# Seventeen of 39 expert tiles taken out of the last phase and put beside the last batch's out-projection and router; the last half's softmax denominators inverted straight from PSUM

## The chip, the core and the metric

The kernel runs on one core of a Trainium2 chip. A core has a matrix engine (TensorE, PE in the profile, with its weight loads as PEld), a vector engine (VectorE, DVE), an activation engine (ScalarE, ACT), a general engine (GpSimd, POOL) and a queue engine (SyncE, SP) that mostly issues DMAs. Each works through its own list of instructions in order; between engines they wait on semaphores. The metric is device microseconds (us) from start to end of one execution, median of several; lower is better.

## What is computed

The input is 4 sequences of 1024 token ids. Cut to what matters:

```
h   = conv_of_one_hot(ids)                        # 3 taps: three gathered table rows of 128 added
x   = layernorm(h)
q, k, v, t = heads(x @ W_qkv)                     # 8 heads of 64
out1 = softmax(q k^T / 8) @ v                     # 1024 keys
out2 = normalised exp(-|i-j|/e) @ t               # no softmax: two scans along the sequence
h   = h + concat(out1, out2) @ W_out + b_out
x   = layernorm(h)                                # router and experts
e   = argmax(x @ Ws + bs);  p = max softmax
h   = h + p * (gelu(x @ W1[e] + b1[e]) @ W2[e] + b2[e])     # 8 experts, hidden size 512
```

All arithmetic of the expert network is float32. A token goes to one expert, so the tokens are sorted by expert before it.

## The kernel before, in words

**Attention.** `phase_attention` holds four batches of four pairs of heads, 16 pairs `u` in all, each of 16 steps (two halves of 512 queries, eight key tiles `kt`). A step is four passes of scores on PE (`qk`, L863 to L869), an exponential on ACT (L639, `probs`), and the product with `v` on PE (`pv`, L899, into `values`). The softmax denominators are the sums of `probs` over the keys: the first two key tiles of a half are added by VectorE (L734), the six others by GpSimd (L614, `psum_keys`), then PE adds over partitions with a matmul by ones (`den`, L922). The sum lies the wrong way for a reciprocal, so SP turns it through DRAM: to `den_by_query`, reciprocal on VectorE (L738), to `den_inverse_rows` and back broadcast to `den`, and GpSimd multiplies (`norm`, L605, into `o_heads`). `probs` is a ring of five (`RING`), so the exponential of a step waits until both `pv` and the sum of five steps before are done.

**The order.** `timetable()` gives each job a number (its time in steps), and each engine's list is the jobs sorted by that number. Work of other batches (gather, layernorm, router) is put between the steps this way. One step is about 2.6 us in the last pairs.

**After attention.** The last batch's out-projection (`out`, L974: 512 tokens by four pairs of heads, twice) is the end of `phase_attention`. `phase_router` follows: layernorm, logits, choice of expert and position of each token for the last batch; then the table of 39 tiles (which expert, which row of the sorted tokens comes first), on VectorE; pad rows written by SP; GpSimd scatters the 1024 last rows to `sorted_rows` in DRAM by eight indirect DMAs (L1053). The eight experts' weights come in at its start (`expert_weights`, L1035). The scatters of batches 0 to 2 (L581) are in attention's lists, the third's behind its last sum.

**Experts.** `phase_experts` runs 39 tiles of 128 rows in a pipeline: SP loads rows (L1216, `xs`), PE transposes them (L1317), ACT copies them out of PSUM (L1259), PE makes the hidden layer (L1326), ACT applies Gelu (L1268), PE makes the output (L1336), VectorE adds the bias, scales and adds `h` (L1298, L1304) and copies the weights of a later tile (L1288), GpSimd takes the row ids (L1233) and scatters the result to `out` (L1243). The phases are blocks of their own; at a block's end all engines meet (`UNCONDITIONAL_BRANCH`), and GpSimd waits there until its scatters have landed.

## Time and profile before

| | us |
|---|---|
| median of 3 runs | 942.64 (937.64 to 942.81) |
| the profiled execution | 936.92, its span 935.2 |
| PE busy | 839.3 |
| POOL busy | 682.1 |
| DVE busy | 577.1 |
| ACT busy | 449.5 |

The span runs from the first to the last instruction in the trace. The page cuts it into 40 slices of 23.4 us and gives each engine a digit for its busy tenths; PEclk is the clock that was granted to TensorE, in tenths of its full 2.4 GHz. The clock has two levels, so a value between is a mixture over the slice. The timeline gives, for each group of instructions, start, duration, engine, line, what is written from what, how many, and in brackets how long the engine had been idle and who ended it.

### The profile page before, as it was taken

The numbers are of one execution on the slowest core, as the hardware profiler recorded it, in microseconds if no ns is written. First come the engines' busy times: TensorE is split into PE (matmuls) and PEld (weight loads), VectorE is DVE, ScalarE is ACT, GpSimd is POOL, SyncE is SP. The second block draws the span as 40 slices with busy tenths as digits, with TensorE's granted clock in tenths as the row PEclk, the third lists the DMA queues.
The fourth block names the chain that finished last, engine by engine and source line by source line (L and its number), as shares of the span: only waits on it lengthen the run. The fifth ranks groups of instructions, "written<-read, shape, count | busy, mean of one in ns | idle before, by whom it ended". The sixth has DMA issues, their size and how long they took to land. (4 is left out here: it accounts for less than half of the span.)

```text
span 935.2 us, 16758 instructions
## 1 busy us (share of the span) xinstructions
PE 839.3 (90%) x6064; PEld 497.8 (53%) x6064; DVE 577.1 (62%) x819; ACT 449.5 (48%) x713; POOL 682.1 (73%) x441
## 2 busy tenths in 40 slices
PE   0589999999999999899999998999999999419996
PEld 0245554545564545455645454556554645319996
DVE  1566668666557786666666866565578651244664
ACT  0344555544446565353456653444475443205663
POOL 4628889878877997688968865887687778234775
PEclk9879999999999999999999998999999999658998
DMA  5200111100001111002001000010000001453331
GB/s 171 73 1 2 30 29 46 29 14 12 13 13 30 34 32 28 13 12 59 13 2 24 12 14 1 13 59 12 13 13 14 20 15 30 164 193 91 90 88 33
DMA packets 57852, 36.45 MB, mean 39 GB/s; under 512 B 41260, under 2 KB 48808, under 8 KB 57777
## 3 DMA queue, kind: packets, MB, share of 16 engines
q1 hardware_dynamic: 52944, 22.83, 10.1%
q0 software_dynamic: 4832, 12.63, 4.2%
q8 instruction: 46, 0.75, 0.4%
q14 instruction: 30, 0.24, 0.1%
HBM read 27.00 MB, written 8.10 MB: 38 GB/s over the span
## 5 line engine op out<-in xcount | busy, mean ns | idle before, releaser
L614 POOL TENSOR_TENSOR psum_keys<-psum_keys,probs 128x1024 f32<-128x1024 f32 x192 | 462.0, 2406 | 131.6 <-ACT probs L639 114.7
L717 DVE TENSOR_REDUCE mx<-max_scores 128x2 f32<-128x1024 f32 x252 | 308.2, 1223 | 199.6 <-PE max_scores L886 198.6
L639 ACT ACTIVATE probs<-scores 128x1024 f32<-128x1024 f32 x256 | 249.5, 1025 | 219.5 <-PE scores L869 219.4
L899 PE MATMUL values<-probs,v 128*64 128x512 f32 x1024 | 242.5, 594 | 0.0
L899 PEld LDWEIGHTS values<-probs,v 128*64 128x64 f32 x1024 | 70.0, 137 | 114.4 <-issue 106.0
L886 PE MATMUL max_scores<-k_hi,q_hi 64*128 64x512 f32 x504 | 118.7, 463 | 11.3 <-DVE mx L717 9.9
L886 PEld LDWEIGHTS max_scores<-k_hi,q_hi 64*128 64x128 f32 x504 | 51.0, 196 | 118.9 <-issue 81.6
L869 PE MATMUL scores<-max_rows,ones_rows 64*128 64x512 f32 x512 | 104.2, 396 | 0.0
L867 PE MATMUL scores<-q_hi,k_lo 64*128 64x512 f32 x512 | 103.7, 395 | 0.0
L865 PE MATMUL scores<-q_lo,k_hi 64*128 64x512 f32 x512 | 103.6, 395 | 0.0
L863 PE MATMUL scores<-q_hi,k_hi 64*128 64x512 f32 x512 | 103.4, 396 | 0.0
L906 PE MATMUL misc<-x,w_qk 128*64 128x512 f32 x248 | 67.4, 622 | 0.6
L1243 POOL DMA_INDIRECT out<-row_out,row_id x39 | 48.2, 1237 | 18.3 <-issue 14.9
L605 POOL TENSOR_TENSOR o_heads<-o_out,den 128x512 f32<-128x512 f32 x32 | 47.5, 1484 | 19.3 <-DMA den<-den_inverse_rows 19.2
L1268 ACT ACTIVATE hid<-scores,w_tile 128x128 f32<-128x128 f32 x156 | 44.6, 369 | 31.7 <-PE scores L1326 31.7
L734 DVE TENSOR_TENSOR psum_keys<-probs 128x1024 f32<-128x1024 f32 x32 | 56.1, 1754 | 4.9 <-ACT probs L639 4.7
L869 PEld LDWEIGHTS scores<-max_rows,ones_rows 64*128 64x128 f32 x512 | 50.6, 187 | 9.8
L867 PEld LDWEIGHTS scores<-q_hi,k_lo 64*128 64x128 f32 x512 | 50.3, 188 | 9.8
L865 PEld LDWEIGHTS scores<-q_lo,k_hi 64*128 64x128 f32 x512 | 50.1, 188 | 10.0
L863 PEld LDWEIGHTS scores<-q_hi,k_hi 64*128 64x128 f32 x512 | 50.0, 189 | 7.9 <-issue 2.4
L693 ACT ACTIVATE den<-misc 128x512 f32<-128x512 f32 x32 | 19.2, 599 | 69.1 <-PE misc L922 69.1
L550 POOL DMA_INDIRECT rows<-table,idx x32 | 34.5, 1078 | 20.5 <-DVE token_rows L745 10.2
(169 smaller groups left out, 908.4 us busy)
## 6 DMA issues: line engine op xcount, KB each, us to landing
den<-den_inverse_rows SPq DMA_DIRECT2D x64, 128.0 KB, 2.9
xs<-sorted_rows SPq DMA_DIRECT2D x39, 129.0 KB, 2.1
expert_weights<-experts SPq DMA_DIRECT2D x8, 578.0 KB, 7.7
max_rows<-neg_max SPq DMA_DIRECT2D x128, 1.0 KB
sorted_rows<-pad_row_s SPq DMA_DIRECT2D x9, 129.0 KB, 2.3
den_by_query<-den SPq DMA_DIRECT2D x64, 2.0 KB
den_inverse_rows<-den_by_query SPq DMA_DIRECT2D x64, 2.0 KB, 2.0
out<-row_out,row_id POOLq DMA_INDIRECT x39, 2.6
```

The lines of the kernel that those rows point to most:

```text
L614: nc.gpsimd.tensor_tensor(ps[half][:], ps[half][:], pr[:, g % RING, :], ALU.add).then_inc(key_sums, 1)
L639: nc.scalar.activation(pr[:, g % RING, :], s_ps[g % 2][:], ACT.Exp, scale=SCALE).then_inc(exp_done, 1)
L717: nc.vector.tensor_reduce(mx2[:, t, :, kt], max_tile(STEPS * u + 2 * t + kt), AX.X, ALU.max).then_inc(red_done, 1)
L734: nc.vector.tensor_tensor(ps[part][:], pr[:, (g - 1) % RING, :], pr[:, g % RING, :], ALU.add).then_inc(first_sums, 1)
L863: nc.tensor.matmul(dst, kh[p][r, keys], qh[p][r, cols(half)], start=True, stop=False)
L865: nc.tensor.matmul(dst, kh[p][r, keys], ql[p][r, cols(half)], start=False, stop=False)
L867: nc.tensor.matmul(dst, kl[p][r, keys], qh[p][r, cols(half)], start=False, stop=False)
L869: last = nc.tensor.matmul(dst, onr[r, :], mr[half][r, :], start=False, stop=True)
L886: last = nc.tensor.matmul(max_tile(n)[:, a, :], queries(qh[p], t)[r, :], kh[p][r, cols(kt)], start=True, stop=True)
L899: last = nc.tensor.matmul(o_ps[r, :], vb[p][:, kt, r], pr[:, g % RING, cols(a)], start=(kt == 0), stop=(kt == TPB - 1))
L906: last = nc.tensor.matmul(place(e)[r, :], w[:, r], xf[:, cols(part)], start=True, stop=True)
L1243: nc.gpsimd.indirect_dma_start(out.rearrange("b t d -> (b t) d"), bass.IndirectOffsetOnAxis(rid[r][:].bitcast(U32), 0), ro[r][:], None, bo ...
```

## The change

`phase_router` and `phase_experts` are gone as phases; what they did is in `phase_attention`, in the same lists by number.

- The first three batches have 3072 tokens. However these fall on eight experts, at least 17 tiles are full (`EARLY`). Behind the count of the third batch (`cn`, 0), GpSimd computes the table of these 17; they read only rows of batches 0 to 2. A second table, of 22 tiles, is computed when the last batch is counted (`cn`, 1).
- For that the router of the third batch is set some 20 steps earlier (second entry of `ROUTER`), its scatters too; the weights of the experts come during attention, in memory that the gathered rows used.
- Tile work begins behind the last scores: transposes of tiles 0 and 1 and the hidden layer of tile 0 stand ahead of the last `pv`; then the parts of the last batch's out-projection and router alternate with tiles, one router step per tile.
- Both tables are made on GpSimd, by 30 and by 27 small operations in a chain, where VectorE made the one table by 18.
- Last half of the last pair (`LAST_HALF`): the last two key tiles' `probs` are not added on GpSimd but enter the `den` matmul themselves (`DIRECT`), and VectorE takes the reciprocal from PSUM and multiplies, a quarter at a time, in place of ACT copies, the way through DRAM and GpSimd's `norm`.
- The copies of weights have a ring of 3 (4 before); Gelu tiles and the last router's square root and exponential now alternate on ACT.

The core of the diff:

```diff
+LAST_HALF, DIRECT = (NPAIR - 1, 1), 2
+X_RING, W_RING = 8, 3
+TAIL = STEPS * NPAIR + 2
...
-            if kt > 1:
+            if kt > 1 and ((u, half) != LAST_HALF or kt < TPB - DIRECT):
                 pool.append((g + 1.5, ("sum", u, half, kt)))
...
         for x, half in ((8, 0), (16, 1)):
+            if (u, half) == LAST_HALF:
+                pe.append((TAIL - 0.55, ("den", u, half)))
+                dve.append((TAIL - 0.2, ("norm", u, half)))
+                continue
...
+    for e, u in enumerate((9, 10, 11, 12, 13, 5, 6, 7)):
+        sp.append((STEPS * u + 9.0, ("w", e)))
+    for t in range(SLOT_TILES):
+        x = TAIL + t
+        sp.append((TAIL - 11.8 + 0.45 * t if t < X_RING else max(x - X_RING + 1.0, TAIL + 9 if t >= EARLY else 0), ("load", t)))
...
+                    elif kind == "norm":
+                        dve.wait_ge(misc_full, MISC_FULL["den", u, part])
+                        dve.wait_ge(pv_done, STEPS * NPAIR)
...
+                        for t in range(QUAD):
+                            tile = slice(t * P, (t + 1) * P)
+                            nc.vector.reciprocal(oc[part][:, tile], place(("den", u, part))[:, tile]).then_inc(last_rcp, 1)
+                            dve.wait_ge(last_rcp, t + 1)
+                            nc.vector.tensor_tensor(ov[:, u % PAIRS, part * HALF + t * P:part * HALF + (t + 1) * P], o_ps[:, tile], oc[part][:, tile],
+                                                    ALU.mult).then_inc(last_norm, 1)
...
+                    if kind == "load":
+                        n, r = part_of(u), u % X_RING
+                        if u in (0, EARLY):
+                            sp.wait_ge(tables_done, n + 1)
...
+                        elif u == EARLY:
+                            sp.wait_ge(pad_out, 16 * (1 + EXPERTS))
+                            sp.wait_ge(scattered[1], 16 * TPB * (BATCH - SPLIT))
...
+                        else:
+                            sp.wait_ge(y_ready, u + 1 - X_RING)
+                            sp.wait_ge(id_done, u + 1 - X_RING)
```

TensorE at the end of attention. Before: a product with the scan result (`from_both`), the last `pv`, the denominators, the whole out-projection, and only after two meetings of all engines the router:

```order
L961 MATMUL misc<-m,from_both 64x128 x8
L899 MATMUL values<-probs,v 64x512 x8
L922 MATMUL misc<-psum_keys,ones_v 64x512 x2
L974 MATMUL scores<-w_out_softmax,o_heads 64x128 x64
L490 UNCONDITIONAL_BRANCH
L1067 UNCONDITIONAL_BRANCH
L1074 MATMUL ps_x<-ident_f,token_rows 128x128 x8
L1078 MATMUL ps_l<-w_router,xt 128x8 x8
```

After, the same place (L1287 transposes a tile's rows, L1296 is its hidden layer, L1305 its output, L1328 the out-projection):

```order
L1315 MATMUL misc<-m,from_both 64x128 x8
L1208 MATMUL values<-probs,v 64x512 x4
L1287 MATMUL max_scores<-ident_f,x_and_w_qk 128x128 x2
L1296 MATMUL scores<-x_turned,w_tile 128x128 x4
L1208 MATMUL values<-probs,v 64x512 x4
L1238 MATMUL scores<-psum_keys,ones_v 64x512 x2
L1238 MATMUL scores<-probs,ones_v 64x512 x4
L1328 MATMUL misc<-w_out_softmax,o_heads 64x128 x32
L1287 MATMUL max_scores<-ident_f,x_and_w_qk 128x128
L1296 MATMUL scores<-x_turned,w_tile 128x128 x4
L1305 MATMUL scores<-w_tile,hid 128x128 x4
L1328 MATMUL misc<-w_out_softmax,o_heads 64x128 x32
```

Tile 0's transposes and hidden layer have come in ahead of the second half of the last `pv`, and tile 1's hidden layer with tile 0's output between the halves of the out-projection.

GpSimd in the last quarter of attention (pair 14, second half), after: the table's operations are followed by this (L847 is the sum of `probs`, L789 the scatters of the third batch, L838 `norm`, L471 and on the rest of the first table):

```order
L437 TENSOR_SCALAR ntile<-base 128x8
L438 TENSOR_TENSOR tiles_taken<-tiles_taken,ntile 128x8
L847 TENSOR_TENSOR psum_keys<-psum_keys,probs 128x1024 x2
L789 DMA sorted_rows<-token_rows,slot 38016x258 x2
L847 TENSOR_TENSOR psum_keys<-psum_keys,probs 128x1024
L789 DMA sorted_rows<-token_rows,slot 38016x258 x2
L847 TENSOR_TENSOR psum_keys<-psum_keys,probs 128x1024 x2
L789 DMA sorted_rows<-token_rows,slot 38016x258 x2
L847 TENSOR_TENSOR psum_keys<-psum_keys,probs 128x1024
L838 TENSOR_TENSOR o_heads<-o_out,den 128x512
L789 DMA sorted_rows<-token_rows,slot 38016x258 x2
L471 TENSOR_TENSOR cmp<-cmp,shift 128x136
```

Before, only the six sums and the `norm` stood here; the eight scatters followed the last sum of all.

GpSimd behind the last batch's count. Before, the eight scatters follow the meeting of the engines at once, the tables being VectorE's:

```order
L1045 UNCONDITIONAL_BRANCH
L1048 MEMSET be 128x8 x2
L1053 DMA sorted_rows<-token_rows,slot 38016x258 x8
L1030 UNCONDITIONAL_BRANCH
L1220 UNCONDITIONAL_BRANCH
```

After, 27 operations of the second table stand ahead of them, of which the last four are here (L814 scatters a finished tile to `out`, L808 takes a tile's row ids):

```order
L474 TENSOR_TENSOR low<-low,row 128x22
L475 TENSOR_SCALAR row<-small,be 128x22
L476 TENSOR_TENSOR low<-row,low 128x22
L477 CAST tile_first_row<-low 128x22
L789 DMA sorted_rows<-token_rows,slot 38016x258 x2
L814 DMA out<-row_out,row_id 4096x128
L789 DMA sorted_rows<-token_rows,slot 38016x258 x6
L808 TENSOR_TENSOR row_id<-x_and_w_qk,none 128x1
```

The last batch's scatters now follow the whole table on this engine, and the row ids of tile 8 follow the scatters.

## Rows read from the trace of the kernel before

**Rows 1.** The page: busy tenths of PE in 40 slices, and its granted clock.

```profile
PE   0589999999999999899999998999999999419996
PEclk9879999999999999999999998999999999658998
```

**Rows 2.** Busy time of each engine in stretches around the end of attention.

```profile
765.00:788.00 23.00, 23.00 (x182) 12.04 (x180) 4.09 (x9) 10.09 (x12) 19.22 (x9) 1.00 0.12 25
788.00:841.00 53.00, 18.05 (x176) 15.11 (x174) 16.09 (x66) 6.99 (x11) 19.85 (x23) 0.64 0.47 164
841.00:930.00 89.00, 83.92 (x663) 78.64 (x662) 52.04 (x114) 52.91 (x196) 55.12 (x77) 0.94 0.29 80
```

**Rows 3.** Timeline of PE and DVE, last `pv` to the last addition to `h`.

```profile
784.49 3.60 PE L899 MATMUL values<-probs,v 128*64 128x512 f32 x16
789.17 1.08 PE L922 MATMUL misc<-psum_keys,ones_v 128*64 128x512 f32 x4 [1.07 <-POOL psum_keys L614]
790.30 3.71 PE L974 MATMUL scores<-w_out_softmax,o_heads 128*64 128x128 f32 x64
802.12 5.83 PE L974 MATMUL scores<-w_out_softmax,o_heads 128*64 128x128 f32 x64 [8.11 <-POOL o_heads L605]
808.00 0.69 DVE L815 TENSOR_TENSOR token_rows<-token_rows,scores 128x512 f32<-128x512 f32 x1 [13.25 <-PE scores L974]
```

**Rows 4.** Timeline of the router phase of the last batch.

```profile
808.97 1.28 ACT L259 ACT_TABLE_LOAD   x1 [18.04 <-PEq L490]
824.47 1.01 POOL L1053 DMA_INDIRECT sorted_rows<-token_rows,slot  x1 [15.35 <-DVE slot L350]
824.59 0.17 DVE L1117 COPY cnt<-ps_r 128x8 f32<-128x8 f32 x1 [0.40 <-PE ps_r L1084]
833.66 0.96 POOL L1053 DMA_INDIRECT sorted_rows<-token_rows,slot  x1 [0.30 <-issue]
```

**Rows 5.** DMA issues on the page: KB each, us from issue to landing.

```profile
xs<-sorted_rows SPq DMA_DIRECT2D x39, 129.0 KB, 2.1
expert_weights<-experts SPq DMA_DIRECT2D x8, 578.0 KB, 7.7
...
sorted_rows<-token_rows,slot POOLq DMA_INDIRECT x32, 2.9
```

**Rows 6.** Timeline of the tiles: a transpose early in the stream, one of Gelu, the last transpose, the last output.

```profile
855.51 0.27 PE L1317 MATMUL ps_xs<-ident_f,xs 128*128 128x128 f32 x1
856.72 1.14 ACT L1268 ACTIVATE hid<-scores,w_tile 128x128 f32<-128x128 f32 x4 [0.58 <-PE scores L1326]
921.94 0.27 PE L1317 MATMUL ps_xs<-ident_f,xs 128*128 128x128 f32 x1
922.94 1.06 PE L1336 MATMUL scores<-w_tile,hid 128*128 128x128 f32 x8
926.63 1.16 PE L1336 MATMUL scores<-w_tile,hid 128*128 128x128 f32 x8 [0.34 <-ACT hid L1268]
```

**Rows 7.** GpSimd alone from the end of a `norm` (pair 14) to its last sum of all.

```profile
728.25:789.02 60.77, 45.72 (x22) 1.00 0.07 15
```

**Rows 8.** Timeline: small GpSimd operations in a chain, and its last six sums.

```profile
687.24 0.20 POOL L271 TENSOR_TENSOR rs<-rs 128x8 f32<-128x8 f32 x1
687.52 0.21 POOL L272 TENSOR_TENSOR rs<-rs 128x8 f32<-128x8 f32 x1
774.11 14.91 POOL L614 TENSOR_TENSOR psum_keys<-psum_keys,probs 128x1024 f32<-128x1024 f32 x6 [0.42 <-ACT probs L639]
```

**Rows 9.** Timeline: router steps of an earlier batch at the full clock.

```profile
721.85 0.66 PE L936 MATMUL misc<-ident_f,token_rows 128*128 128x128 f32 x4
745.79 1.05 PE L944 MATMUL misc<-w_router,x_router 128*64 128x8 f32 x32
```

**Rows 10.** Timeline of DVE: one instruction beside GpSimd's sums, and without them.

```profile
756.74 2.05 DVE L332 TENSOR_TENSOR onehot_b<-prio,first 128x64 bf16<-128x64 f32 x1
822.07 0.22 DVE L332 TENSOR_TENSOR onehot_b<-prio,first 128x64 bf16<-128x64 f32 x1
```

More of the change, by code:

```diff
@@ new lines, in timetable @@
+        for x, half in ((6.9, 0), (14.9, 1)) if b < LAST else ((1.5, 0), (2.5, 1)):
+            pe.append((after + x, ("out", b, half)))
+            dve.append((after + x + (0.6 if b < LAST else 0.4 + 0.05 * half), ("out", b, half)))
+        when = ROUTER[min(max(b - (BATCH - 3), 0), 2)]
+        for half in range(2):
+            dve.append((after + when["stats"][half], ("rstats", b, half)))
+            pe.append((after + when["rt"][half], ("rt", b, half)))
+            act.append((after + when["rt"][half] + 0.3, ("rt", b, half)))
@@ new lines, in timetable @@
+        dve.append((after + when["var"], ("rvar", b)))
+        act.append((after + when["var"] + (0.41 if b < LAST else 0.55), ("rsqrt", b)))
+        dve.append((after + when["root"], ("rroot", b)))
+        (pool if b < LAST else dve).append((after + when["scale"], ("rscale", b)))
+        for t in range(TPB):
+            if b < LAST:
+                act.append((after + when["xn"] + (t // 2 if b < SPLIT - 1 else t // 4) * 2 + 0.01 * t, ("rxn", b, t)))
+            else:
+                (act if t < QUAD else dve).append((after + when["xn"] + 0.01 * (t % QUAD), ("rxn", b, t)))
@@ new lines, in timetable @@
+        pe.append((after + when["lg"], ("lg", b)))
+        dve.append((after + when["lg"] + 0.3, ("lg", b)))
+        for i in range(3):
+            dve.append((after + when["choose"][i], ("choose", b, i)))
+        act.append((after + when["choose"][0] + (0.9 if b < LAST else 0.1), ("rex", b)))
+        pe.append((after + when["rk"], ("rk", b)))
+        dve.append((after + when["rk"] + (0.3 if b < LAST else 0.2), ("rk", b)))
+        for i in range(2):
+            dve.append((after + when["place"][i], ("place", b, i)))
@@ new lines, in timetable @@
+        for i in range(QUAD):
+            pool.append((after + when["scatter"] + (1.5 if b < LAST else 0.01) * i, ("scatter", b, i)))
+    for n, (x, y, table) in enumerate(((STAGE * LAST + 39.7, 0.5, (41.1, 50.0)), (STAGE * BATCH + 8.4, 0.2, (8.75, 8.8)))):
+        pe.append((x, ("cn", n)))
+        dve.append((x + y, ("cn", n)))
+        pool.append((STAGE * (LAST + n) + table[0] - 0.1, ("sort", n)))
+        for i in range(2):
+            pool.append((STAGE * (LAST + n) + table[i], ("table", n, i)))
@@ L165, in counted @@
     return {e: n + 1 for n, e in enumerate(e for e in order if e[0] in kinds)}
[L168 removed]
+MISC_FULL = counted(PE_ORDER, ("q", "k", "v", "den", "xt", "tp", "out", "rt", "lg", "rk", "cn"))
 COPIED = counted(ACT_ORDER, ("v", "den", "rt"))
@@ L184, in home @@
         return "scores", 1, half
-    if kind == "out" and u == LAST:
-        return "scores", 0, half
+    if kind == "den" and (u, half) == LAST_HALF:
+        return "scores", 1, 1
     return "bank", 0, 0
@@ L276, in norm_scale_pool @@
     nc.gpsimd.tensor_tensor(rs[:, 7, :], rs[:, 0, :], rs[:, 6, :], ALU.mult).then_inc(scale_ready, 1)
-def norm_rows(nc, act, dst, src, rs, scale_ready, xn_ready, b, tiles=TPB):
-    act.wait_ge(scale_ready, b + 1)
-    for t in range(tiles):
-        nc.scalar.activation(dst[:, t, :], src[:, t, :], ACT.Identity, bias=rs[:, 7, t:t + 1], scale=rs[:, 6, t:t + 1]).then_inc(xn_ready, 1)
 def route_tiles(c, sb):
@@ L376, in add, with phase_attention @@
         self.n += k
-def phase_attention(nc, c, ids, table, wqk, wv, wt_t, wo, wsr, small, ident, inv_sums, b_out, row_ids, xd, di):
+def phase_attention(nc, c, ids, table, wqk, wv, wt_t, wo, wsr, small, ident, inv_sums, b_out, row_ids, xd, experts, pad_row, out, di):
     with ExitStack() as ctx:
@@ L541, in _, with link @@
             def _(pool):
+                def link(ins):
+                    ins.then_inc(steps.sem, 1)
+                    steps.add(1)
+                    pool.wait_ge(steps.sem, steps.n)
+                last_token = pool.alloc_register("last_token")
+                pool.reg_mov(last_token, TOKENS - 1)
                 pool.wait_ge(ids_in, 16)
```

723 lines of the change are left out of this document (331 added, 392 removed).

## The prediction, made before the changed kernel ran

> **What bounds the kernel now.** The busy slices come first: PE is at 9 tenths through attention, falls to 4 and 1, and is at 9 again, and the granted clock falls with it [rows 1]. So there are three stages. Attention is TensorE's until 788 [rows 2]. From 788 to 841 PE is busy for 18.05 of 53 us at a granted clock of 0.64, so it stands mostly still, and half of what it does is at 1.2 GHz. From 841 it is busy again (83.92 of 89 us). The timeline says what the hole is: the last half's denominators go through DRAM, and the second half of the out-projection waits 8.11 us for them; it then takes 5.83 us where the first half took 3.71, for the same 64 matmuls, so the clock had gone to its lower level in the wait [rows 3]. The router follows with nothing beside it, from 808.7 to the count at 824.6; then eight scatters from 824.47 to 834.6 [rows 4], their landing and the first tile's load. The tiles are PE-bound: 32 transposes from 855.51 to 921.94 are 66.43 us, 2.076 us a tile, of which the transpose takes 0.27 and the hidden layer and the output some 1.06 each [rows 6]. From the last transpose to the end of the span are 935.2 - 921.94 = 13.3 us.
>
> So the change can take at most the hole of 53 us, and it has 17 tiles, 17 x 2.076 = 35.3 us, to put in it. What it does get is decided by when tile 17, the first that needs the last batch, may start. I work out that moment on the old trace's axis.
>
> **Attention itself.** Removed from GpSimd: two sums of 14.91/6 = 2.48 us. Added ahead of its last sum: the first table, 30 operations, each 0.28 us after the one before [rows 8], 8.5 us; and the third batch's eight scatters, 1.31 us from one to the next (833.66 - 824.47 over seven gaps) [rows 4], 10.5 us. Net 19.0 - 5.0 = 14.0 us. GpSimd is idle for 60.77 - 45.72 = 15.05 us in that stretch [rows 7], so it ends about when it did. But it is late in the middle: by the ring of five, an exponential waits for the sum five steps before, and the insertions come in a lump. Following the two lists from sum to sum I get exponentials up to 1.6 us late. Bounds: 0 (all inside the idle time) and 5 (the ring gives nothing). I take 1.5. The weights' eight loads of 578 KB, 7.7 us each to landing [rows 5], lie in attention too; nobody waits for them there, and the row transfers behind them are issued about three steps ahead. I take 0; the price if that cover is gone stands under the rivals.
>
> **From the last scores to the out-projection's end.** The last `pv` ended at 788.1. Ahead of its second half stand now two transposes (0.54), ACT's copy (about 0.7 with the wait) and four matmuls (1.06): 2.3 us. With the 1.5: 791.9. Denominators: three sources in place of one, 3 x 1.08 = 3.2 us [rows 3], and no wait for GpSimd, whose last of four sums is done: 795.1. First half of the out-projection 3.7: 798.8. A transpose, tile 1's hidden layer, tile 0's output, 2.4: 801.2. Second half at the full clock, 3.7: 804.9, against 807.95. The reciprocal of 128x128 from PSUM has no row; with the multiplication I bound four of them from below by four times 0.6 us, twice a copy of that size on ACT or DVE, and from above by four times 1.5. Either way the first quarter is ready before 801.2 and the rest inside the 3.7 of matmuls, so it costs nothing. What goes there are ACT's copies, the DRAM path and the 8.11 us wait; what is late next is PE itself.
>
> **The last batch's router.** It took 15.9 us alone, from the addition's end (808.7) to the count (824.59). Now each link is at the full clock but queued behind a tile's work on its engine. In the new lists, from the second half's end: addition and statistics 2.2 (0.69, 0.8, 0.64); tile 1's addition and a copy of weights 1.8; table load and root 1.6 [rows 4]; scale 1.5; normalised rows 1.65; then on ACT the table load back and tile 3's Gelu, 1.28 + 1.14 [rows 4, 6], and its output 1.06, ahead of the transposes; twice 0.66 and a 0.6 copy, 2.5 [rows 9]; tile 5's hidden layer and tile 4's output 2.4; logits 1.05 [rows 9]; a weight copy and the choice 3.2; tile 5's addition and copy, PE's count and its copy 2.4. Sum 23.8, so the count is copied at 828.7. If no link waited for a tile it would be about 14; if each waited a full tile, ten times 2.1 more than 14, 35.
>
> The table loads are where the Trainium skill sees more than the trace. The row has 1.28 us [rows 4]. By the skill ("ScalarE: Activation LUTs", What ACT_TABLE_LOAD costs) every switch is about 2.66 us, as a drain of 1.38 comes with the load. Four loads on the path would by that make the time 5.5 us longer than I forecast.
>
> **The last scatters.** GpSimd makes the second table first: 27 operations and a row id, 28 x 0.28 = 7.8 us: 836.5. (The row's operations have 8 columns, some here up to 176; if all of these cost what a 1024-column sum costs by the column, 0.43 us more, five of them add 2.) Then eight scatters with one tile's result between, 9 x 1.31 = 11.8: 848.3. The last was issued 1.3 before that and lands 2.9 after issue [rows 5]: 849.9. Tile 17's load, 0.5 to issue and 2.1 to land [rows 5]: 852.5. The pad rows go out on SP meanwhile and are done. Until then PE has tiles 0 to 16. Its own work, from 804.9 with 15 more outputs and the router's 3.6, would be through at about 840, so it waits: the row ids of tile 8 stand behind the scatters, the load of tile 16 behind those, and PE stands for some 7 us before the transposes of 16 and 17.
>
> **The rest.** Tile 17's transpose at 852.5; 21 transposes later, 43.6 us, the last; and 13.3 us: 909.4. A wait of 8.11 us had put the clock down in attention's end [rows 3], so I take 2 us for matmuls at 1.2 GHz after this one (0 to 4; the first five tiles after 841 lost about 4). Span 911.5: 23.7 us less than 935.2. The ring of 3 for the weights costs nothing: a copy is issued behind the addition of the tile three before in both versions, so its wait is met when it gets there. The profiled execution's own time, 936.92, would become 913.2. The median of the three runs is 5.7 above that execution, and two of the four times known are near 937; halfway, the forecast is **916 us** against 942.64.
>
> **Rivals.** (a) *The tail becomes PE-bound.* If links of the router do not queue behind tiles and the count comes 12 us or more earlier, tile 17 is there when PE wants it. PE then works from 804.9 through 38 tiles (78.9) and the router's matmuls (3.6): 887.4, and the end of the last tile, 7.4: 894.8, a time of 896 to 902. For it: no long wait is among the links. Against: lists in fixed order, where one late Gelu holds ACT, PE and DVE in turn.
> (b) *The chain is longer.* One DVE instruction took 2.05 us beside GpSimd's sums and 0.22 without [rows 10]. If the router's and table's small steps lose that way beside tiles, or the order costs the full 35, the count comes about 11 us later: 927. The skill speaks for this one: the "GPSIMD Engine Reference" (Specifications) has GpSimd's memory interfaces shared with VectorE and contended by VectorE instructions with two SBUF inputs. The trace agrees with it in the pair of rows; the long GpSimd operations that did it there are absent in the tail.
> (c) *Early tiles do not run early.* If tile 0 is held (its table, its weights, the memory it takes over) until the last batch is placed, 17 tiles are hidden by nothing and only the denominators' wait and the phases' meetings go: 8 + 4 us, 930 to 938. Against: all that it waits for is done by pair 15 in the lists.
> (d) *Slower.* Attention loses more than the tail gains. The place: the weights' loads on SP's queue beside the rows of maxima that `qk` waits for. One load that PE must sit out costs up to its 7.7 us [rows 5], eight of them 62, a time near 975. It turns the sign from 23.7 / 8 = 3 us of standing still per load. Against: about three steps, 8 us, of lead.
>
> **How the numbers follow.** Forecast's own case (tile 17 held by the scatters, 904 to 921): 0.58. (a) 0.18, (b) 0.14, (c) 0.07, (d) 0.03. A measurement of this kernel tells about 1%, 9.4 us, from no change, so the limit is 933.2. Faster by more: the forecast, (a), nearly all of (b) and half of (c), 0.92; within 1%: rest of (c) and a little of (d), 0.05; slower 0.03. The range holds the own case with its bounds, most of (a) and most of (b): 899 to 928.
>
> **What would show it.** Tile outputs between the out-projection's halves, the second at about 3.7 us. Exponentials of the last pair no more than 2 us apart from before. The count copied 24 us after the out-projection; the last scatter about 20 after that. A wait of PE before the transposes of tiles 16 and 17, ended by `sorted_rows`' load; and 2.08 us per tile afterwards. If that wait is missing, (a) was right. If PE stands still inside attention behind the weights' loads, (d). If the router's links are spread over more than 30 us, (b).

## The result and the profile after

The changed kernel takes 927.44 us (median of four runs, 927.03 to 930.28) against 940.14 (four runs, 935.82 to 942.81). The ratio is 0.9876, 95% interval 0.9826 to 0.9925: 12.7 us faster, where 26.6 were forecast. The profiled execution took 927.03, with a span of 925.2 where the forecast had 911.5.

The page's slices show where the hole of before [rows 1] went. PE dips only to 6 and 7 tenths, the clock to 7.

```profile
PE   0489999999999999999999999999999987976894
POOL 4628889878877998778968777688666889337873
PEclk9979999999999999999999999999999999979798
```

Attention first. Windows of the changed kernel (busy us of each engine, in brackets the instructions, then the granted clock, the DMA share and GB/s): the last pair; the router with tiles between its links; the tiles after it; PE's wait.

```profile
745.00:790.00 45.00, 36.87 (x226) 17.94 (x224) 20.87 (x14) 18.18 (x20) 41.81 (x29) 0.96 0.21 54
807.20:832.00 24.80, 18.87 (x145) 17.34 (x145) 13.57 (x52) 16.28 (x42) 6.98 (x10) 0.79 0.14 41
832.00:848.30 16.30, 15.37 (x151) 14.40 (x151) 10.31 (x24) 9.07 (x35) 12.89 (x31) 1.00 0.29 95
848.30:860.00 11.70, 0.05 (x1) 0.00 (x0) 1.50 (x4) 0.34 (x2) 9.52 (x11) 0.64 0.31 102
```

In the last pair GpSimd is busy 41.81 of 45 us and PE 36.87: GpSimd is the bound there. Its timeline shows the third batch's scatters between the sums, and behind them an exponential that waits for a sum (in brackets the idle time and what ended it). Two such waits stand for five, 7.8 us together:

```profile
753.99 0.97 POOL L789 DMA_INDIRECT sorted_rows<-token_rows,slot  x1 [0.30 <-issue]
754.98 2.37 POOL L847 TENSOR_TENSOR psum_keys<-psum_keys,probs 128x1024 f32<-128x1024 f32 x1
757.29 1.28 POOL L838 TENSOR_TENSOR o_heads<-o_out,den 128x512 f32<-128x512 f32 x1
758.73 1.00 POOL L789 DMA_INDIRECT sorted_rows<-token_rows,slot  x1 [0.17 <-issue]
...
766.70 1.03 ACT L873 ACTIVATE probs<-scores 128x1024 f32<-128x1024 f32 x1 [1.55 <-POOL psum_keys L847]
...
777.56 1.02 ACT L873 ACTIVATE probs<-scores 128x1024 f32<-128x1024 f32 x1 [2.25 <-POOL psum_keys L847]
...
787.93 1.96 ACT L873 ACTIVATE probs<-scores 128x1024 f32<-128x1024 f32 x2 [1.96 <-PE scores L1178]
```

The last pair of exponentials starts at 787.93, in before at 782.60: 5.3 later. To see where, I number the 256 exponentials (16 to a pair of heads, 64 to a batch) and take differences of their starts in the timeline, with the two kernels that matter most below:

| kernel | 0 to 112 | 112 to 208 | 208 to 240 | 240 to 254 | sum |
|---|---|---|---|---|---|
| before | 310.8 | 292.3 | 87.4 | 34.4 | 724.9 |
| changed | 311.1 | 284.3 | 93.7 | 40.8 | 729.9 |
| before, choice split | 310.1 | 284.8 | 87.4 | 32.2 | 714.6 |
| changed, scatters after | 311.2 | 284.8 | 92.3 | 30.5 | 718.8 |

The change loses 6.3 + 6.4 us in the last three pairs, and gains 8.0 in batches 1 and 2, where I had looked for nothing. Each row is one execution, and small differences in it say little: the first column, in which no experiment changes anything, lies between 310.0 and 311.3 in all fourteen kernels, and 240 to 254 takes 41.7 to 42.6 in the seven others that leave that pair as it is in the changed kernel. The loss in pair 13 has its row: ScalarE stands 4.19 us for GpSimd's scale ahead of the third batch's rows, which the new list enters four steps earlier than the old one did (25.45 for 29.45), and an exponential is behind it.

```profile
681.45 0.20 POOL L324 TENSOR_TENSOR rs<-rs 128x8 f32<-128x8 f32 x1
681.69 1.65 ACT L890 ACTIVATE token_rows<-token_rows,rs 128x128 f32<-128x128 f32 x4 [4.19 <-POOL rs L324]
683.72 1.00 ACT L873 ACTIVATE probs<-scores 128x1024 f32<-128x1024 f32 x1
```

The tail, in the timeline of the changed kernel. The wait of 8.11 us for the denominators [rows 3] is gone: a reciprocal of 128x128 from PSUM takes 0.96, its multiplication 0.29, and the out-projection's second half 3.71 at the full clock instead of 5.83. The count is copied at 831.78 [rows 4 had 824.59]. From there GpSimd makes the second table until 844.45, and the scatters, whose slots were there at 833.79, begin at 845.01.

```profile
803.48 3.71 PE L1328 MATMUL misc<-w_out_softmax,o_heads 128*64 128x128 f32 x64
...
831.78 0.16 DVE L1088 COPY cnt<-misc 128x8 f32<-128x8 f32 x1
...
832.14 0.19 POOL L418 TENSOR_SCALAR ntile<-cnt 128x8 f32<-128x8 f32 x1 [0.36 <-DVE cnt L1088]
...
833.62 0.17 DVE L410 SCALAR_TENSOR_TENSOR slot<-first,t 128x8 int32<-128x8 f32 x1
...
840.64 0.76 DVE L1099 COPY w_tile<-weights_of_experts 128x1156 f32 x1 [0.39 <-issue]
...
840.74 0.89 POOL L445 TENSOR_TENSOR fold<-cmp 128x88 f32<-128x88 f32 x1
...
844.24 0.21 POOL L477 CAST tile_first_row<-low 128x22 int32<-128x22 f32 x1
...
845.01 1.47 POOL L789 DMA_INDIRECT sorted_rows<-token_rows,slot  x1 [0.55 <-issue]
...
856.43 0.96 POOL L789 DMA_INDIRECT sorted_rows<-token_rows,slot  x1 [0.30 <-issue]
857.42 0.20 POOL L808 TENSOR_TENSOR row_id<-x_and_w_qk,none 128x1 int32<-128x1 int32 x1
...
860.09 0.47 PE L1287 MATMUL max_scores<-ident_f,x_and_w_qk 128*128 128x128 f32 x1 [11.74 <-DMA x_and_w_qk<-sorted_rows]
```

The transposes of tiles 16, 17 and 18 start at 860.09, 863.77 and 866.41. The first two are at the lower clock, at least in part: they take 0.47 and 0.42 us, the third 0.27. The last starts at 906.55, 20 tiles after 866.41, 2.007 us a tile where it was 2.076 [rows 6]. After the last result's scatter is issued, the span goes on for 11.5 us:

```profile
core 0 of [0], span 925.2 us
...
913.70 0.98 POOL L814 DMA_INDIRECT out<-row_out,row_id  x1 [0.52 <-issue]
```

In before it was 5.9, from this row of the same view to 935.2:

```profile
929.29 0.97 POOL L1243 DMA_INDIRECT out<-row_out,row_id  x1 [0.45 <-issue]
```

### The profile page after: what moved, and what is told of

Its sections match the earlier page's. It is cut to its first block, busy times and chain, and to the rows that moved or that the text cites. A ratio compares the mean times of both kernels' runs of the same rounds, so it can differ in the third digit from the quotient of the medians.

```text
span 925.2 us, 16676 instructions
## 1 busy us (share of the span) xinstructions
PE 835.9 (90%) x6107; PEld 488.1 (53%) x6107; DVE 591.0 (64%) x808; ACT 450.8 (49%) x714; POOL 694.9 (75%) x498
## 4 chain that ended last, share of the span: by engine, by line
PE 66%; DVE 11%; POOL 10%; issue 7%; DMA 3%; ACT 1%; SPq 1%; DVEq 0%; POOLq 0%; ACTq 0%
PE values L1208 18%; PE max_scores L1195 8%; PE misc L1215 5%; PE scores L1172 5%; PE scores L1176 5%; PE scores L1178 5%; PE scores L1174 5%; DVE mx L967 4%; POOL psum_keys L847 3%; PE misc L1328 3%; PE misc L1224 3%; PE misc L1238 3%; DVE psum_keys L984 2%; POOL out L814 2%; PE scores L1305 2%
## 5 line engine op out<-in xcount | busy, mean ns | idle before, releaser
L847 POOL TENSOR_TENSOR psum_keys<-psum_keys,probs 128x1024 f32<-128x1024 f32 x190 | 458.3, 2412 | 121.5 <-ACT probs L873 104.8
L1195 PE MATMUL max_scores<-k_hi,q_hi 64*128 64x512 f32 x504 | 117.4, 462 | 15.6 <-DVE mx L967 14.8
L1176 PE MATMUL scores<-q_hi,k_lo 64*128 64x512 f32 x512 | 101.4, 392 | 0.0
L1174 PE MATMUL scores<-q_lo,k_hi 64*128 64x512 f32 x512 | 101.4, 392 | 0.0
L1178 PE MATMUL scores<-max_rows,ones_rows 64*128 64x512 f32 x512 | 101.2, 391 | 0.0
L814 POOL DMA_INDIRECT out<-row_out,row_id x39 | 45.5, 1168 | 41.6 <-DVE row_out L1111 29.7
L1215 PE MATMUL misc<-x_and_w_qk 128*64 128x512 f32 x248 | 67.3, 621 | 0.5
L984 DVE TENSOR_TENSOR psum_keys<-probs 128x1024 f32<-128x1024 f32 x32 | 60.4, 1888 | 10.8 <-ACT probs L873 10.7
L838 POOL TENSOR_TENSOR o_heads<-o_out,den 128x512 f32<-128x512 f32 x31 | 45.1, 1453 | 15.2 <-DMA den<-den_inverse_rows 15.2
L1176 PEld LDWEIGHTS scores<-q_hi,k_lo 64*128 64x128 f32 x512 | 48.6, 186 | 11.2
L1174 PEld LDWEIGHTS scores<-q_lo,k_hi 64*128 64x128 f32 x512 | 48.6, 186 | 10.4
L751 POOL DMA_INDIRECT weights_of_experts<-table,idx x32 | 34.8, 1089 | 20.8 <-DVE token_rows L1006 10.7
L1296 PE MATMUL scores<-x_turned,w_tile 128*128 128x128 f32 x312 | 46.0, 294 | 3.9 <-ACT x_turned L903 3.5
```

The source lines that it names most:

```text
L814: nc.gpsimd.indirect_dma_start(out.rearrange("b t d -> (b t) d"), bass.IndirectOffsetOnAxis(rid[r][:].bitcast(U32), 0), ro_t[r], None, bou ...
L847: nc.gpsimd.tensor_tensor(ps[half][:], ps[half][:], pr[:, g % RING, :], ALU.add).then_inc(key_sums, 1)
L984: nc.vector.tensor_tensor(ps[part][:], pr[:, (g - 1) % RING, :], pr[:, g % RING, :], ALU.add).then_inc(first_sums, 1)
L1174: nc.tensor.matmul(dst, kh[p][r, keys], ql[p][r, cols(half)], start=False, stop=False)
L1176: nc.tensor.matmul(dst, kl[p][r, keys], qh[p][r, cols(half)], start=False, stop=False)
L1178: last = nc.tensor.matmul(dst, onr[r, :], mr[half][r, :], start=False, stop=True)
```

## The experiments

Twelve kernels ran, in four lots, each beside the kernel before on the same chip, whose median was 938.45 in the first lot, then 940.54, 939.49 and 938.0. The changed kernel's 927.44 is from an earlier lot, so differences to it under 2 us say little.

### The second table on VectorE

```diff
-        pool.append((STAGE * (LAST + n) + table[0] - 0.1, ("sort", n)))
+        where = pool if n == 0 else dve
+        where.append((STAGE * (LAST + n) + table[0] - 0.1 * (n == 0), ("sort", n)))
         for i in range(2):
-            pool.append((STAGE * (LAST + n) + table[i], ("table", n, i)))
+            where.append((STAGE * (LAST + n) + table[i], ("table", n, i)))
```

> The changed kernel with one thing moved: the second table (24 to 27 small operations that give the late tiles their expert and first row) is made on VectorE instead of GpSimd. Theory A, the late tiles wait for GpSimd's list: the last batch's scatters start when the slots are there, 833.9 instead of 845.0, the last ends at 846.2, the row id of tile 8 follows, and the loads of tiles 16 and 17 land at about 849 instead of 860. PE's wait of 11.7 us shrinks to under 3, and the time goes from 927 to 915 to 917. Theory B, VectorE pays instead: its weight copies for the tiles stand behind the table's 6 us (25 operations of 0.25), PE starves for them between 834 and 842 as long as it waited afterwards, and the time stays at 922 to 927.

Measured: 919.59 us, ratio 0.9797 (0.9756 to 0.9838). PE's wait for `sorted_rows` is gone. Scatters start 0.28 us after the slots are there; the table's operations take 0.16 to 0.45 on VectorE. But its weight copies do stand behind them, and PE shows it: a copy starts at 841.44, behind table operations, and the hidden layer that needs it comes 3.14 us late. In this kernel's windows before and during the table PE is at 17.37 of 24 and 8.75 of 12, at a clock of 0.73 and 0.53.

```profile
812.00:836.00 24.00, 17.37 (x150) 15.78 (x149) 11.66 (x43) 13.77 (x37) 7.16 (x10) 0.73 0.16 47
836.00:848.00 12.00, 8.75 (x43) 8.01 (x43) 9.21 (x33) 2.91 (x11) 9.43 (x9) 0.53 0.60 184
848.00:860.00 12.00, 11.94 (x103) 11.35 (x103) 7.74 (x19) 7.78 (x30) 10.36 (x16) 1.00 0.40 110
```

```profile
841.44 0.76 DVE L1107 COPY w_tile<-weights_of_experts 128x1156 f32 x1 [1.13 <-issue]
...
842.31 2.05 PE L1304 MATMUL scores<-x_turned,w_tile 128*128 128x128 f32 x8 [3.14 <-issue]
```

So A's wait was real, and 7.9 of 11.7 us came off the time. B's mechanism is there too; that it accounts for all of the third that is missing is an inference.

### Four sums on VectorE

```diff
+ON_VECTOR = ((14, 1, 5), (15, 0, 3), (15, 0, 5), (15, 1, 3))
...
-                pool.append((g + 1.5, ("sum", u, half, kt)))
+                (dve if (u, half, kt) in ON_VECTOR else pool).append((g + 1.5, ("sum", u, half, kt)))
```

> The changed kernel with four of GpSimd's sums over key tiles given to VectorE: one in pair 14, two in the first half of pair 15, one in its second half. Theory A, GpSimd's list sets the last pair's exponentials (they start 5.3 us later than before): 4 x 2.6 us less on GpSimd, the last exponential comes back by 4 to 5 us, the time goes from 927 to 922 or 923. Theory B, sums of both engines at once slow each other (one VectorE sum took 3.41 us at 749.42 beside a GpSimd sum, the quickest 1.22): the last exponential comes back by less than 1.5 us and the time stays within 2 us. Theory C: the end isn't held by attention at all but by what follows, since PE stands for 11.7 us later on: everything after the out-projection moves up with it, so a gain in attention should come through whole; if it does not, the later wait has another cause than the scatters.

Measured: 924.22, ratio 0.9855 (0.9809 to 0.9900). Attention took 726.0 us by the table's measure against 729.9: 3.9, where A had 4 to 5, and only 2.3 of that lie in pair 15 (38.5 for 40.8). So it is nearer A than B. It is not more, and not because the sums slow each other (they took 1.22 and 1.23 here): VectorE now waits 6.21 us for a GpSimd sum, and its maxima, the row transfer and PE are behind that.

```profile
763.02 1.22 DVE L984 TENSOR_TENSOR psum_keys<-psum_keys,probs 128x1024 f32<-128x1024 f32 x1 [6.21 <-POOL psum_keys L848]
...
769.50 0.80 PE L1184 MATMUL scores<-max_rows,ones_rows 64*128 64x512 f32 x2 [5.19 <-DMA max_rows<-neg_max]
```

### The denominators' part alone, in the kernel before

```diff
+            if (u, half) == LAST_HALF:
+                pe.append((s0 + x + 3.5, ("den", u, half)))
+                dve.append((s0 + x + 3.7, ("norm", u, half)))
+                continue
             act.append((s0 + x + 1.55, ("o", u, half)))
```

> The kernel before with one part of the change alone: the last half's denominators come from three matmuls per head, with two sums fewer on GpSimd, and VectorE inverts them from PSUM; everything else as before, no early tiles. Theory A, this part is worth the wait of 8.11 us and the second half at the full clock (5.83 to 3.7): the time goes from 940 to 930 to 932, and of the changed kernel's 12.7 us only 2 to 5 are left for the 17 early tiles. Theory B, the part is worth little by itself, as PE's wait only changes its name (four reciprocals with nothing beside them): 936 to 940.

Measured: 937.94, ratio 0.9990 (0.9963 to 1.0017). Theory A fell: by the interval the part brings at most 3.5 us. The two halves now run as 7.16 us without a pause, but the next phase begins only when GpSimd is through. GpSimd has the third batch's scatters to issue there, and its drain at the block's end takes 4.64 us more:

```profile
798.35 7.16 PE L1000 MATMUL scores<-w_out_softmax,o_heads 128*64 128x128 f32 x128
...
804.48 0.96 POOL L587 DMA_INDIRECT sorted_rows<-token_rows,slot  x1 [0.30 <-issue]
...
812.46 0.15 POOL L1074 MEMSET be<- 128x8 f32 x2 [7.02 <-POOLq L496]
```

In this profile the way from the last exponentials to the router's first instruction is 4.4 us shorter than in before (22.0 for 26.4), so something of the wait did go. But attention is 6.6 us longer (731.4 by the table's measure). 3.4 of that lie in 112 to 208, which the edit does not touch, and 3.7 in 240 to 254, where a VectorE instruction of 128x8 took 2.25 us beside a GpSimd sum (0.17 in the trace of before) and the maxima behind it were late. Whether attention is longer in this kernel as a rule or only in this execution, one profile does not show; by the median the part brings nothing.

### The row id of tile 8 first

```diff
-        pool.append((x - 1 + 0.7, ("ids", t)))
+        pool.append((TAIL + 6.5 + 0.01 * t if t in (X_RING - 1, X_RING) else x - 1 + 0.7, ("ids", t)))
```

> The changed kernel with GpSimd's row ids of tiles 7 and 8 ahead of the second table instead of behind it and behind the scatters, so that tile 16, which needs no row of the last batch, can be loaded early. Theory A: tile 16 runs at 849 instead of 860, which takes one tile at the lower clock (3.7 us) from behind the scatters; tile 17 starts at 860, and the time goes from 927 to 923 or 924. Theory B: the row id isn't what holds tile 16's load (a pad row's transfer or another wait does): no difference.

Measured: 926.73, ratio 0.9871 (0.9826 to 0.9915). Tile 16 did run early, at 851.24, and PE's wait shrank to 8.72 us. But now tile 17 is the one after the wait, at 862.32, and takes the lower clock (tile 18 at 866.01, where it had been 866.41); the table begins 1.0 us later, mostly because the count is later (copied at 832.70 for 831.78) and a little behind the two row ids. So neither theory holds whole. The row id did hold tile 16's load; moving that one tile across the wait is worth nearly nothing, as the slow tile behind it only changes its number.

### The choice split, alone, in the kernel before

```diff
-            dve.append((after + 51.4, ("choose", b)))
-            act.append((after + 52.3, ("rex", b)))
+            for x, part in ((51.55, 0), (53.4, 1), (59.4, 2)):
+                dve.append((after + x, ("choose", b, part)))
+            act.append((after + 52.45, ("rex", b)))
```

> The kernel before with one part of the change alone: the router's choice of an expert on VectorE, one block of instructions that waits for ScalarE inside, is entered in the list in three parts, for all four batches as far as they are in attention; nothing else is moved. In the trace of before the exponentials of pairs 7 and 11 (numbers 114 to 116 and 178 to 180) lie 11.39 and 11.82 us apart, in the changed kernel's 6.91 and 6.19, with PE waiting 2.96 us for VectorE's k_lo behind the block and its clock low after. Theory A, the split gave that: 8 to 10 us come off attention and the time goes from 940 to 930 to 932, most of what the whole change brings. Theory B, it came from other moves in attention (the third batch's router earlier, the scans of the last batch placed elsewhere): within 2 us of before.

Measured: 929.53, ratio 0.9900 (0.9865 to 0.9934). Theory A: 11.0 us, by this one step. Attention is 10.3 us shorter in the table above, 7.5 of it from 112 to 208: the exponentials 114 to 116 and 178 to 180 are 6.56 and 6.58 us apart (374.33 to 380.89, 561.51 to 568.09) where they were 11.39 and 11.82. The trace of before shows the mechanism at the second: the block of small operations is ahead of `k_lo` on VectorE, one of them takes 2.00 us beside a GpSimd sum, the bank that PE's denominators need is freed 2.96 us late, and PE comes back at a granted clock of 0.50 between 571.7 and 577 (a 512-column pass takes 0.63 instead of 0.40). The waits agree over the whole span: PE waits for `k_lo` four times in before, 8.1 us in all, twice here, 1.2 us, and once in the changed kernel, 0.8 us.

```profile
568.46 2.00 DVE L332 TENSOR_TENSOR onehot_b<-prio,first 128x64 bf16<-128x64 f32 x1
...
570.99 0.69 DVE L728 TENSOR_TENSOR k_lo<-misc,k_hi 128x512 fp32r<-128x512 f32 x1
571.74 1.97 PE L922 MATMUL misc<-psum_keys,ones_v 128*64 128x512 f32 x4 [2.96 <-DVE k_lo L728]
...
574.66 0.63 PE L865 MATMUL scores<-q_lo,k_hi 64*128 64x512 f32 x2
```

### The choice joined again, in the changed kernel

```diff
-lg=47.6, choose=(51.55, 53.4, 59.4),
+lg=47.6, choose=(51.4, 51.41, 51.42),
```

> The changed kernel with the split of the router's choice undone for the first two batches: the whole block stands on VectorE ahead of k_lo again, as in before (three numbers of the list). It is the counterpart of the split made alone, which took before from 940 to 929.5. Theory A, parts add: exponentials 114 to 116 and 178 to 180 are over 11 us apart again, the time goes from 927 to 936 to 938, and all that the change brings without the split (17 early tiles, no wait for denominators, the phases joined) is 3 us. Theory B, the parts overlap (a lag in attention would let GpSimd catch up before pair 15): 930 to 933.

Measured: 930.39, ratio 0.9914 (0.9884 to 0.9945). The exponentials are 11.2 and 11.7 us apart again (376.48 to 387.65, 565.07 to 576.77), PE waits 8.2 us for `k_lo` again, four times, and attention takes 736.2 against 729.9, 6.3 more. The median rises by only 3 us (between lots), which is B's range; A's 936 is above all eight runs. But B's mechanism does not show: 240 to 254 take 42.3 us, no less than in the changed kernel. PE's later wait is 8.30 instead of 11.74, but not because time was caught up: the 502 matmuls between the last exponentials and that wait took 55.61 us of PE's time at a granted clock of 0.86 here, 53.29 at 0.92 there, and tile 16 starts 71.2 us after the last exponentials for 72.2. And the profiled execution, the slowest of the eight, is 7.0 us longer than the changed kernel's, the fastest of its four. So the split is worth 11 by itself and, by the medians, some 3 in the changed kernel; what takes up the rest stays open.

### The third batch's rows two steps later

```diff
-          dict(stats=(11.4, 19.4), var=23.4, root=24.9, scale=25.1, xn=25.45, ...
+          dict(stats=(11.4, 19.4), var=23.4, root=24.9, scale=25.1, xn=27.45, ...
```

> The changed kernel with one number altered: ScalarE's normalised rows of the third batch are entered two steps later (27.45 instead of 25.45), as in the trace ScalarE stands 4.19 us at 677.5 for GpSimd's scale before them, with exponentials behind it. Theory A: exponentials 216 to 218 come 5 us apart again instead of 8.65, and 3 to 4 us of the time go, 927 to 923 or 924. Theory B, GpSimd's list decides attention's end whatever ScalarE does earlier: the gain is eaten by the last pair, under 1 us.

Measured: 923.61, ratio 0.9830 (0.9795 to 0.9865). Theory A. Exponentials 216 to 218 are 4.75 us apart (673.36 to 678.11), 208 to 240 take 89.8 for 93.7, and it comes through whole.

### A drain in GpSimd's gap

```diff
+    pool.append((TAIL + 0.8, ("drain", 0)))
...
+                    elif kind == "drain":
+                        pool.drain()
```

> The changed kernel with one instruction more: GpSimd drains in its idle stretch after attention (794.5 to 805.7). From the last scatter's start to the span's end it is 11.5 us in the changed kernel, 5.9 in before, and in before a block of the program ends twice on the way; each of GpSimd's block ends takes some 7 us there. Theory A, what GpSimd does at a block's end grows with the indirect transfers since the last drain (103 in the changed kernel, 39 in before): now 39 again, the end falls to about 6 us, the drain itself hides in the idle stretch, and the time goes from 927 to 921 or 922. Theory B, the end is long for another reason (semaphores, the length of the program): 11 us as before, and the time is 927 or, if the drain delays the first tile's output, up to 930.

Measured: 921.30, ratio 0.9808 (0.9777 to 0.9839). Theory A. The end is 6.85 us:

```profile
core 0 of [0], span 919.3 us
...
912.45 0.98 POOL L817 DMA_INDIRECT out<-row_out,row_id  x1 [0.52 <-issue]
```

All profiles fit one line. From the last scatter's start to the span's end (spans are printed to 0.1): 4.88 us with 26 indirect transfers since GpSimd's last drain (the last kernel below), 5.86 to 5.91 with 39 (before and the two kernels built on it), 6.63 and 6.85 with 47 (two kernels with this drain), 11.12 to 11.51 with 103 (the changed kernel and all others built on it without a drain): 0.08 us for each, (11.3 - 4.88)/77. The drain at the end has a row of its own (durations in ns), here the changed kernel's and before's:

```profile
L648 POOLq DRAIN  x1: 8489/8489/8489, 916.1 to 916.1; - x1
```

```profile
L1208 POOLq DRAIN  x1: 3234/3234/3234, 931.7 to 931.7; - x1
```

It takes 3.90 us in this kernel and 2.18 in the last one below. Before's two earlier block ends have 4.64 us with 56 transfers and 0.70 with 8, so it is the transfers and not the program's end: (8.49 - 0.70)/95 is 0.08 again. The end is 4.65 us shorter here; the other 1.5 of the 6.1 that the time fell are within what the lots differ by.

### Thirteen early tiles

```diff
-EARLY = -((EXPERTS * (P - 1) - SPLIT * SEQ) // P)
+EARLY = 13
```

> The changed kernel with 13 early tiles instead of 17; the other four are done with the late ones, whose table has 26 entries. It prices a hidden tile. Theory A, hidden tiles are worth their full 2.0 us as long as the late tiles wait for GpSimd: four more behind the scatters, less what the old tile 16 already cost there (3.7 us), so 4 to 8 us longer, 931 to 935. Theory B, the end is fixed by something that early tiles do not touch: within 2 us of 927.

Measured: 932.22, ratio 0.9929 (0.9893 to 0.9964), 4.8 us more; PE waits 16.22 us instead of 11.74. Theory A, at its low side: four tiles fewer are 8.0 us at 2.007, less the 3.7 that tile 16 cost behind the wait anyway.

### The three edits together

The table on VectorE with `table=(9.65, 10.65)` for its parts, the rows at 27.45, the drain at `TAIL + 0.8`.

> The changed kernel with three edits that each helped by themselves: the second table on VectorE (now cut in three parts between tiles' steps), ScalarE's rows of the third batch two steps later, GpSimd's drain in its idle stretch. Theory A, the three act at different places (tail, pair 13, end) and add up: 7.4 + 3.5 + 5.7 = 16.6 us, 927 to 911, a little less if the cut table delays nobody (909). Theory B, they share one chain (PE's work from the out-projection on, with its low clock): the table's part and the rows' part overlap and the time is 914 to 918.

Measured: 912.44, ratio 0.9701 (0.9672 to 0.9731): 15.0 of the 16.6 us of A, which is nearer than B. The table was also cut between tiles' steps here, so it is not quite the first run's.

### The third batch's scatters behind attention

```diff
-rk=38.9, place=(41.4, 43.4), scatter=44.75),
+rk=38.9, place=(41.4, 43.4), scatter=64.7),
...
-        x = TAIL + t
+        x = TAIL + 2.9 + t
-        sp.append((TAIL - 11.8 + 0.45 * t if t < X_RING else ...
+        sp.append((TAIL - 3.9 + 0.05 * t if t < X_RING else ...
```

> The changed kernel with the third batch's eight scatters behind attention on GpSimd (its idle stretch of 11 us there) instead of inside pair 15, and with the early tiles' steps 2.9 later in every list, so that tile 0 comes after the last batch's root. Theory A, these scatters are what makes GpSimd late in the last pair: exponentials 240 to 254 take 32 to 35 us again instead of 40.8, so attention ends 6 to 8 us earlier; the early tiles start some 8 us later, which PE's later wait of 11.7 us pays; the time goes from 927 to 918 to 921. Theory B, the first table and its 21 operations did it: exponentials as in the changed kernel (over 39 us), and the time 927 to 935, as the tiles are later. Theory C, attention gains but the tail is full: PE no longer waits for the late tiles and ends up to 8 us later, no gain in the time.

Measured: 918.05, ratio 0.9764 (0.9735 to 0.9793). Theory A, and more: exponentials 240 to 254 take 30.5 us instead of 40.8. Those 10.3 us are about the eight scatters at 1.31, 10.5, so GpSimd's idle time hid next to nothing of them. The edit also moves the first tiles' loads out of pair 15, but in the changed kernel's trace these are issued from 769.71 on, when the exponentials were already waiting for GpSimd's sums. The first tile's transpose starts 8 us later (799.47) and PE still waits 12.99 us for `sorted_rows`, so that costs nothing.

### Both

> The three edits of the combined kernel and the third batch's scatters behind attention, with the early tiles' steps 2.9 later; the drain stands after the last batch's scatters between two tiles here. Theory A, both work: attention ends 6 to 8 us earlier than in the combined kernel and half of that arrives: 905 to 908. Theory B, with the table on VectorE PE is busy from tile 0 on without a pause, so tiles that start later cost what attention gains: the same as the combined kernel within 3 us.

Measured: 904.56, ratio 0.9626 (0.9595 to 0.9658), 8 us below the combined kernel and 35 below before. Theory A, just under its range. Between 795 and 860 PE is busy 54.03 of 65 us here, 46.48 in the changed kernel; the work in it is not quite the same, as attention ends 14.8 us earlier here. First this kernel, then the changed one:

```profile
795.00:860.00 65.00, 54.03 (x455) 51.17 (x456) 40.13 (x121) 36.98 (x125) 33.49 (x44) 0.89 0.35 102
```

```profile
795.00:860.00 65.00, 46.48 (x454) 41.49 (x450) 32.87 (x94) 27.11 (x82) 30.86 (x52) 0.86 0.19 60
```

## Where the prediction failed, and where it held

The forecast was 26.6 us, the measurement 12.7. The mechanism was right in its outline: the last tiles wait for GpSimd's scatters, and PE waits for them before tile 16. Four terms of the sum failed: attention's loss, the second table, PE's wait that follows from them, and the end. 927.44 lies inside the range only at its edge, which reached to 928 for the sake of rival (b); that is luck. The forecast's moment for tile 17 was 852.5; it was 863.77. By its own steps:

- **The room.** "At most the hole of 53 us" counts PE's own 18.05 us in that stretch [rows 2]. Idle were 35, which the 35.3 us of tiles would fill; the sum does not use it.
- **Attention, +1.5 (0 to 5).** This step failed, twice. The loss is 12.8 us: 6.3 in pairs 13 and 14, 6.4 in pair 15. In pair 15 the mechanism named (GpSimd's insertions delay exponentials) is there and mis-sized: the run with the scatters elsewhere gives back 10.3. The working said that 14.0 us of added work fit into 15.05 us of idle time [rows 7]. That idle time was an average over 61 us; in the last pair, with the scatters in it, GpSimd was the bound. In pair 13 it is another one, ScalarE's rows ahead of an exponential, for which the prediction had nothing; that run gives back 3.9. The 2.4 us left in pairs 13 and 14 no run takes apart; the first table begins there, and its 30 operations took 7.9 + 3.2 us for the 8.5 taken. Against the loss stand 8.0 us of gain in batches 1 and 2, for which the prediction had no term, though the diff shows the split of the choice and [rows 10] is one of its slow instructions. By the run with the choice joined again, 6.0 of them are the split's. The net, +5.3, lies just outside the bound, but as a sum of two large errors: that it is so near is luck.
- **Last scores to the out-projection's end.** 784.1 to 804.9 was forecast, 20.8 us; it took 19.3, 787.93 to 807.2. Right, with the tile between the halves, the second half at 3.71 and the reciprocals hidden behind the first. By themselves, in before, these parts bring nothing by the median and at most 3.5 us; the phase's end waits for GpSimd there.
- **The router's links, 23.8.** 24.7, from 807.2 to 831.94. Right. The four table loads took 1.28 us each; the root starts 1.30 after its load does (809.55 and 810.85). By the Trainium skill ("ScalarE: Activation LUTs", What ACT_TABLE_LOAD costs) a drain of about 1.38 us comes with each. The trace differs: ScalarE is busy until 809.54 ahead of that load, and nothing but the load lies between it and the root.
- **The second table, 7.8.** Mis-sized: 12.3. Five operations that ran beside a weight copy of VectorE took 0.69 to 0.89 us, some 2.5 more in all than their like in the first table; the others took 0.19 to 0.66 us, the wide ones more than the 8-column row that the 0.28 was taken from. The prediction had 2 us for width in a parenthesis and left it out of the sum. The Trainium skill ("GPSIMD Engine Reference", Specifications) has GpSimd's SBUF interfaces shared with VectorE, with contention for VectorE instructions in a 2-port perf mode or with two SBUF inputs. The trace agrees with the sharing; a weight copy has one input, and no run shows in which mode it ran. The prediction gave this page to rival (b) alone.
- **The scatters, 11.8.** 12.4. Right. Nothing was said of their waiting 11.2 us with their slots ready, which is where the table's place costs; the run with the table on VectorE shows it.
- **PE's wait, 7.** Mis-sized with the terms before it: 11.74, ended by `sorted_rows` as forecast, before tile 16. The lower clock afterwards, 2 us: 860.09 to 866.41 are two tiles in 6.3 us for 4.0, so 2.3. Right. (Its bound, "about 4" for the first five tiles after 841, is 2.5 by the old trace, where they took 12.8 us, from 840.56 to 853.40, for 10.4.)
- **The end, 13.3.** Mis-sized: 18.65 from the last transpose. The row of before was a block with 39 indirect transfers; the change joins the phases to one with 103. The faster tiles (20 at 2.007) gave 1.4 back.

Together: 2.3 later at the out-projection's end, 0.9 in the router, 4.7 in the table, 1.1 in the scatters with the result between them, 2.2 to tile 17, and 2.4 behind it: 13.7 us with the rounding, which is 925.2 - 911.5.

**The rivals.** (a) did not occur: PE waited. (b) had the right time, 927, by another sum: the links took 24.7 us, not more than 30; of its mechanism only the table's five operations, some 2.5 us, are there. (c) no: tiles ran between the out-projection's halves. (d) no: no wait for a row transfer behind the weights' loads.

**Where the gain went.** 17 early tiles hide 34 us, and an early tile is worth its price only as long as the late ones are not made later. PE takes them up at 860.09, and in the trace of before it had its first tile at 840.56. Of these 19.5 us, attention is 5.3; the way from the last exponentials to the count's copy 1.9 (43.9 for 42.0); and the way from there to the tile 12.3 (28.3 for 16.0), the second table ahead of the scatters. The split of the choice brings nearly all of the measured 12.7 when made alone (11.0), and by the medians 3 inside the changed kernel, so the gains of the parts do not simply add; the runs do not show what takes up the difference.

## What to carry to other kernels

Idle time of an engine hides added work only where it stands: read the window in which the work goes in, at the grain of the ring that makes others wait. A change's smallest edit in a list (one block entered in three parts) can be worth more than its subject, so each moved row needs a look at what stands behind it on its engine. When phases are joined, price the end again.

## What the runs showed of the hardware that was not expected

- GpSimd's drain took 0.70 us with 8 indirect transfers since the last one, 3.23 with 39 and 8.49 with 103, 0.08 us for each; the end of the program grew with it. A drain in an idle stretch took 4.65 us off the end.
- A VectorE instruction of 128x8 took 0.17 us in one execution and 2.25 in another, beside a GpSimd sum; behind it, and two other slow ones of the same block, PE stood for 3.89 us. That such instructions are a part of why one kernel's runs lie 930.94 to 944.15 apart is not shown.
- VectorE's reciprocal of 128x128 from PSUM took 0.96 us, a multiplication of that size 0.29.
